# Cross-attention with a ternary feed-forward on one core: the residual laid out two rows a partition, and the stores that leave from it

## The chip, the core and the metric

The kernel runs on one core of a Trainium2 chip. The metric is device time in microseconds (us) of that core; the times are medians of several runs. Where a duration of one instruction is meant, it comes from one profiled execution. The engines are named as in the profile: PE (TensorE), PEld (its weight loads), DVE (VectorE), ACT (ScalarE), POOL (GpSimd) and SP, whose queue issues every transfer of this kernel.

## What is computed

There are B = 16 batches of SQ = 112 rows, D = 256 wide, and a context of SK = 375 rows a batch; everything is float32. Cut to what matters:

```python
def reference(x, ctx, Wq, bq, Wk, bk, Wv, bv, weight, gamma, beta):
    q = layernorm(x) @ Wq.T + bq;  k = ctx @ Wk.T + bk;  v = ctx @ Wv.T + bv
    x = x + softmax(q @ k.T) @ v                       # x1, the residual
    xn = layernorm(layernorm(x)) * gamma + beta
    scale = max(|xn|) / 127                            # one maximum over all 16 batches
    xq = round(xn / scale) * scale
    wq = alpha * sign(weight) * (|weight| > 0.7 * mean(|weight|))
    return x + xq @ wq.T
```

The one maximum over everything cuts the kernel in two: no output row can be finished before the last batch's normalised rows are known.

## The kernel before

**Loop over batches.** Up to about 87 us the kernel goes through the 16 batches: scores, softmax, context product, value projection. The line that matters here is L722: DVE adds the attention result to x + bv and leaves the residual of batch b in `x1_sb[:, b, :]`, a tile of 112 partitions (one row of a batch a partition) by 16 batches by 256 values. It raises `x1_ready`. `x_sb`, which held the input, is read for the last time for a batch before that (its row sums and its normalisation, and POOL's addition of bv at L256), and is used again for the output: `out_sb = x_sb` (L94). L575 or L753 normalises the residual to z, L422 transposes z on PE, L583 or L859 applies gamma and beta into `y_t`, and L759 takes the largest absolute value of a unit.

**The end.** After the last batch's transpose (L422 for batch 15) and its maximum, L501 and L504 spread the maximum over partitions, L865 to L873 make the scale, and then the output is worked off in nine pieces of the list `PIECES` (L48): two single batches, then seven pairs. For each piece

- ACT (L647) or, for pieces 0 and 2, DVE (L878) rounds `y_t` into `y_r`. The rounded values are read as float16 halves of float32 words (`y_q`, L98), so neighbouring rows lie 4 bytes apart.
- PE first takes a rounding offset off (`take_off_offset`, L429, two matmuls a batch). The first four pieces' are issued ahead, between the transposes of batches 14 and 15 (L493 to L495); those of pieces 6, 7 and 8 come in the piece loop.
- PE multiplies the rounded rows by the weights (L519, two matmuls a batch). The rows are the stationary operand, so that each piece's product lies in PSUM with one row of the batch a partition and a pair's two batches side by side, 512 values.
- DVE (`finish`, L884) scales it, adds the residual from `x1_sb`, writes `out_sb` and raises `finished`.
- SP (L234) waits for `finished` and stores the piece. A partition of a pair holds one row of each of two batches, which lie apart in the output, so a pair leaves as 224 rows of 1 KB.

SP's queue is in program order: all loads, whose slots are freed by PE (L191, L195), and then the nine stores. Its last load is issued when PE has finished the context product of batch 11.

Of the kernel before, what the change touches and what calls it, by code (L numbers as in the profile page):

```python
# [22 lines left out]
def cross_attention_then_ternary_ffn(nc, x, ctx, ctx_t, wqk, wvf, bv, out):  # L23
    B, SQ, D = x.shape
    SK = ctx.shape[1]
    KD = D // P
    KT = 3
    TP = SK // KT
    assert SK == KT * TP and TP <= P and D == KD * P and SQ <= P and B == 16
    ROWS = B * SQ  # L30
    W2 = KD * D
    TP16 = TP - TP % 16

# [11 lines left out]
    UNITS = [(0, 2), (2, 4), (4, 6), (6, 8), (8, 10), (10, 12), (12, 14), (14, 15), (15, 16)]  # L45
    Z_ON_DVE = 15

    PIECES = [(0, 1), (1, 2)] + [(b, b + 2) for b in range(2, B, 2)]  # L48
    ROUND_BY = {"dve": (0, 2), "act": (1, 3, 4, 5, 6, 7, 8)}
    EARLY = 4  # L50

# [9 lines left out]
    with ExitStack() as stack:  # L61
        def sb(name, shape, dt=F32):
            return stack.enter_context(nc.sbuf_tensor(name, shape, dt))
# [4 lines left out]
        def sem(name):  # L68
            return stack.enter_context(nc.semaphore(name))
# [23 lines left out]
        x_sb = sb("x_sb", [SQ, B, D])  # L93
        out_sb = x_sb  # L94
        x1_sb = sb("x1_sb", [SQ, B, D])
        y_t = sb("y_t", [P, KD, ROWS])
        y_r = sb("y_r", [P, KD, ROWS])
        y_q = y_r[:, :, :].bitcast(F16).rearrange("p k (s h) -> p k s h", h=2)[:, :, :, 0]  # L98
        ctx_t_sb = sb("ctx_t_sb", [P, RT, KD * SK])
        ctx_sb = sb("ctx_sb", [TP, RC, KT * D])  # L100

# [4 lines left out]
        probs = sb("probs", [SQ, 2, SK])  # L106
        probs_t = sb("probs_t", [TP, 2, KT * SQ])
        o_hi, o_lo = sb("o_hi", [P, 2, KD * SQ], F32R), sb("o_lo", [P, 2, KD * SQ], F32R)
# [11 lines left out]
        w_q = sb("w_q", [P, KD, D], F16)  # L120
# [8 lines left out]
        ps_tail = [ps_sc[0], ps_sc[1], ps_pt, ps_o, ps_q, ps_xn, ps_z, ps_att, ps_sc[0]]  # L129
# [22 lines left out]
        att_in_psum, xbv_ready, x1_ready = sem("att_in_psum"), sem("xbv_ready"), sem("x1_ready")  # L152
# [7 lines left out]
        max_in_psum, max_step, inv_ready, out_scale_ready = sem("max_in_psum"), sem("max_step"), sem("inv_ready"), sem("out_scale_ready")  # L160
        rounded = {"act": sem("rounded_act"), "dve": sem("rounded_dve")}
        finished, ffn_in_psum, stored = sem("finished"), sem("ffn_in_psum"), sem("stored")

        def at_least(eng, semaphore, n):
            if n > 0:
                eng.wait_ge(semaphore, n)

        def after_piece(semaphores, by, n):
            name = next(e for e, pieces in by.items() if n in pieces)
            return semaphores[name], by[name].index(n) + 1  # L170
# [12 lines left out]
        @block.sync  # L183
        def _(sp):
            def load_x(n):
                lo, hi = X_PARTS[n]
                sp.dma_start(x_sb[:, lo:hi, :], x[lo:hi].rearrange("b s d -> s b d")).then_inc(x_in[n], 16)

            def load_ctx_t(b):

                at_least(sp, scores_ready, b - RT + 1)  # L191
                sp.dma_start(ctx_t_sb[:, b % RT, :], ctx_t[b]).then_inc(ctx_t_in[b % RT], 16)

            def load_ctx(b):
                at_least(sp, o_in_psum, b - RC + 1)  # L195
                sp.dma_start(ctx_sb[0:TP16, b % RC, :], ctx_rows[b][0:TP16, :]).then_inc(ctx_in[b % RC], 16)
                sp.dma_start(ctx_sb[TP16:TP, b % RC, :], ctx_rows[b][TP16:TP, :]).then_inc(ctx_in[b % RC], 16)

            load_x(0)

            sp.dma_start(wqk_sb[:, W2 + D:], wqk[:, W2 + D:]).then_inc(wk_in[1], 16)
            sp.dma_start(wqk_sb[:, D:W2], wqk[:, D:W2]).then_inc(wq_in[1], 16)
            sp.dma_start(wqk_sb[:, W2:W2 + D], wqk[:, W2:W2 + D]).then_inc(wk_in[0], 16)
            sp.dma_start(wqk_sb[:, 0:D], wqk[:, 0:D]).then_inc(wq_in[0], 16)
            load_x(1)
            load_ctx_t(0)
            load_x(2)
            load_ctx_t(1)
            load_ctx(0)
            load_x(3)  # L210
            sp.dma_start(wv_sb[:, :], wvf[:, 0:W2]).then_inc(wv_in, 16)
            load_ctx_t(2)
            load_ctx(1)
            sp.dma_start(bv_all[:, :], bv.partition_broadcast(SQ)).then_inc(bv_in, 16)
            load_x(4)
            load_ctx_t(3)
            load_ctx(2)
            load_ctx_t(4)
            load_ctx(3)
            load_x(5)  # L220
            sp.dma_start(wf_sb[:, :], wvf[:, W2:2 * W2 + 2 * KD]).then_inc(wf_in, 16)
            load_ctx_t(5)
            load_ctx(4)
            load_ctx_t(6)
            load_ctx(5)
            load_x(6)
            load_ctx_t(7)
            for b in range(6, B):
                load_ctx(b)
                if b + 2 < B:  # L230
                    load_ctx_t(b + 2)
            for n, (lo, hi) in enumerate(PIECES):
                sp.wait_ge(finished, n + 1)
                sp.dma_start(out[lo:hi].rearrange("b s d -> s b d"), out_sb[:, lo:hi, :]).then_inc(stored, 16)  # L234
            sp.wait_ge(stored, 16 * len(PIECES))

        @block.gpsimd
# [56 lines left out]
        def _(pe):  # L294
# [57 lines left out]
            def transpose_probs(b):  # L352
# [4 lines left out]
                for j in range(KT):  # L357
                    last = nc.tensor.transpose(ps_pt[0:TP, j * SQ:(j + 1) * SQ], probs[:, b % 2, j * TP:(j + 1) * TP],  # L358
                                               ident[0:SQ, 0:SQ])
# [65 lines left out]
            def take_off_offset(n):  # L425
                lo, hi = PIECES[n]
                for k in range(KD):
                    for b in range(hi - lo):
                        nc.tensor.matmul(ps_tail[n][0:SQ, b * D:(b + 1) * D], minus_offset[:, :], w_q[:, k, :],  # L429
                                         start=(k == 0 and b == 0), stop=False, skip_group_check=True)  # L430
# [5 lines left out]
            for k in (1, 0):  # L436
                pe.wait_ge(wk_in[k], 16)
                for m in range(KD):
                    last = nc.tensor.matmul(ps_att[:, m:m + 1], wk_sb[:, k, m * P:(m + 1) * P], bq_sb[:, k:k + 1],  # L439
                                            start=(k == 1 and m == 0), stop=(k == 0), skip_group_check=True)  # L440
# [4 lines left out]
                for m in range(KD):  # L445
                    last = nc.tensor.matmul(ps_sc[m][:, 0:D], wq_sb[:, k, m * P:(m + 1) * P], wk_sb[:, k, :],  # L446
                                            start=(k == 1), stop=(k == 0))
# [59 lines left out]

            for n, (lo, hi) in enumerate(PIECES):
                if n in (6, 7):

                    pe.wait_ge(max_step, 2)
                    take_off_offset(n)
                if n == 8:
                    pe.wait_ge(finished, 1)
                    take_off_offset(n)
                pe.wait_ge(*after_piece(rounded, ROUND_BY, n))
                for b in range(lo, hi):
                    for k in range(KD):
                        last = nc.tensor.matmul(ps_tail[n][0:SQ, (b - lo) * D:(b - lo + 1) * D],  # L519
                                                y_q[:, k, b * SQ:(b + 1) * SQ], w_q[:, k, :],  # L520
                                                start=False, stop=(b == hi - 1 and k == KD - 1), skip_group_check=True)
                last.then_inc(ffn_in_psum, 1)

        @block.scalar
        def _(act):
# [119 lines left out]
            for n in ROUND_BY["act"]:  # L645
                cols = slice(PIECES[n][0] * SQ, PIECES[n][1] * SQ)
                nc.scalar.activation(y_r[:, :, cols], y_t[:, :, cols], ACT.Identity,  # L647
# [3 lines left out]
        def _(dve):  # L651
# [224 lines left out]
            def round_piece(n):  # L876
                cols = slice(PIECES[n][0] * SQ, PIECES[n][1] * SQ)
                nc.vector.tensor_scalar(y_r[:, :, cols], y_t[:, :, cols], act_inv[:, :], ROUND, ALU.mult, ALU.add)\  # L878
                  .then_inc(rounded["dve"], 1)

            def finish(n):
                lo, hi = PIECES[n]
                dve.wait_ge(ffn_in_psum, n + 1)
                nc.vector.scalar_tensor_tensor(out=out_sb[:, lo:hi, :].rearrange("p b d -> p (b d)"), scalar=out_scale[0:SQ, :],  # L884
                                               in1=x1_sb[:, lo:hi, :].rearrange("p b d -> p (b d)"),
                                               in0=ps_tail[n][0:SQ, 0:(hi - lo) * D],
                                               op0=ALU.mult, op1=ALU.add).then_inc(finished, 1)

# [4 lines left out]
            for n in range(len(PIECES)):  # L893
                finish(n)
# [32 lines left out]
```

## Times and profile before

| | us |
|---|---|
| median of 3 runs | 104.21 (103.86 to 106.05) |
| the profiled execution's own time | 104.28 |
| its span, first to last instruction | 102.3 |
| PE busy | 94.0 (92% of the span) |
| DVE busy | 69.6 (68%) |
| ACT busy | 55.6 (54%) |
| POOL busy | 29.0 (28%) |

The profiled execution's time is 1.98 us more than its span; this lies around the span. Busy shares are averages over the loop, in which PE does nearly everything, and an end of about 12 us, in which the limits differ from stretch to stretch.

### The profile page before, as it was taken

Reading aid. Unit: us, or ns where it says so; the run is one execution under the profiler, and the core shown is the slowest. Engines: PE = TensorE matmul, PEld = TensorE weight load, DVE = VectorE, ACT = ScalarE, POOL = GpSimd, SP = SyncE. Lnnn points to the kernel's source line nnn. Section 1 sums busy time; section 2 is a strip of 40 time slices with the busy share of each in tenths; the row PEclk is TensorE's granted clock in tenths of the full one; section 3 lists DMA queues with packets and bytes.
Section 4 is the critical chain, followed back from the end, with each engine's and each line's share of the span. In section 5 each row is a group of like instructions: output and inputs, shape, how many; then the busy total and the mean of one; then the engine's idle time right before and its main releaser. Section 6 shows DMA issues by size and latency. Waiting matters only on the chain.

```text
span 102.3 us, 1976 instructions
## 1 busy us (share of the span) xinstructions
PE 94.0 (92%) x626; PEld 81.1 (79%) x626; DVE 69.6 (68%) x233; ACT 55.6 (54%) x135; POOL 29.0 (28%) x52
## 2 busy tenths in 40 slices
PE   5999989999999999999999999999999998577930
PEld 5886759978879797889798797979789797566920
DVE  0423377648849599992698797529898677879960
ACT  5003346455666845862797558267835856519800
POOL 3202020426326354434033433302326332200000
PEclk9999999999999999999999999999999999999999
DMA  2999999999999998484419458330400000000895
GB/s 59 237 296 264 288 278 287 291 248 335 278 228 283 246 238 251 115 275 152 148 12 293 136 166 236 96 119 10 150 0 0 0 0 3 10 0 8 236 293 180
DMA packets 9610, 17.25 MB, mean 169 GB/s; under 512 B 1088, under 2 KB 5296, under 8 KB 9600
## 3 DMA queue, kind: packets, MB, share of 16 engines
q1 hardware_dynamic: 9600, 17.13, 60.3%
q8 instruction: 5, 0.08, 0.3%
q14 instruction: 5, 0.04, 0.2%
HBM read 15.29 MB, written 1.84 MB: 167 GB/s over the span
## 4 chain that ended last, share of the span: by engine, by line
PE 90%; DVE 3%; ACT 2%; issue 1%; DVEq 0%
PE ps_o L373 20%; PE ps_sc L348 20%; PE ps_att L391 11%; PE ps_pt L358 6%; PE ps_sc L446 4%; PE ps_xn L311 3%; PE ps_q L325 3%; PE ps_z L422 3%; PE ps_z L297 2%; PE ps_q L336 2%; PE ps_xn L336 2%; PE ps_xn L325 2%; PE ps_att L439 2%; PE ps_sc L519 1%; PE ps_sc L429 1%; PE ps_att L404 1%
## 5 line engine op out<-in xcount | busy, mean ns | idle before, releaser
L373 PE MATMUL ps_o<-probs_t,ctx_sb 125*128 125x112 f32 x186 | 23.2, 274 | 0.0
L348 PE MATMUL ps_sc<-ctx_t_sb,q_t 128*112 128x375 f32 x64 | 22.9, 479 | 0.0
L373 PEld LDWEIGHTS ps_o<-probs_t,ctx_sb 125*128 125x128 f32 x186 | 22.3, 192 | 0.0
L256 POOL TENSOR_TENSOR x_sb<-x_sb,bv_all 112x256 f32<-112x256 f32 x16 | 11.6, 729 | 25.9 <-DVE neg_max L693 25.9
L262 POOL TENSOR_TENSOR rstd<-ve,minus_half 112x1 f32<-112x1 f32 x16 | 8.8, 549 | 18.7 <-DVE ve L737 18.7
L553 ACT ACTIVATE probs<-ps_sc,neg_max 112x375 f32<-112x375 f32 x16 | 9.2, 572 | 8.9 <-DVE neg_max L693 8.9
L348 PEld LDWEIGHTS ps_sc<-ctx_t_sb,q_t 128*112 128x112 f32 x64 | 10.1, 177 | 4.6 <-ACT q_t L546 0.4
L693 DVE TENSOR_REDUCE neg_max<-ps_sc 112x1 f32<-112x375 f32 x16 | 8.7, 544 | 6.5 <-PE ps_sc L348 6.5
L575 ACT ACTIVATE z<-x_sb,shift,rstd 112x256 f32<-112x256 f32 x15 | 9.1, 609 | 3.5 <-DVE shift L744 3.5
L242 POOL TENSOR_TENSOR rstd<-ve,minus_half 112x2 f32<-112x2 f32 (+1 forms) x9 | 6.5, 727 | 14.4 <-DVE ve L663 14.4
L706 DVE TENSOR_TENSOR o_lo<-ps_o,o_hi 128x224 fp32r<-128x224 f32 x15 | 5.7, 383 | 6.8 <-ACT o_hi L568 6.7
L391 PE MATMUL ps_att<-wv_hi,o_hi 128*112 128x256 f32 x30 | 9.9, 410 | 0.0
L655 DVE BATCH_NORM_STATS2 stats<-x_sb 112x6 f32<-112x256 f32 x16 | 6.3, 411 | 3.8 <-DMA x_sb<-x 3.8
L583 ACT ACTIVATE y_t<-ps_z,wf_sb,gamma_n 128x224 f32<-128x224 f32 (+1 forms) x17 | 8.0, 522 | 1.2 <-PE ps_xn L422 0.7
L358 PE MATMUL ps_pt<-ident,probs 112*125 112x112 f32 x48 | 8.1, 277 | 0.5 <-ACT probs L553 0.5
L568 ACT CAST o_hi<-ps_o 128x224 fp32r<-128x224 f32 x15 | 5.2, 346 | 6.1 <-PE ps_o L373 6.0
L722 DVE SCALAR_TENSOR_TENSOR x_sb<-ps_att,inv_sum,x_sb 112x256 f32<-112x256 f32 x16 | 7.6, 474 | 0.9 <-PE ps_att L404 0.6
L391 PEld LDWEIGHTS ps_att<-wv_hi,o_hi 128*112 128x112 f32 x30 | 5.1, 175 | 3.7
L561 ACT COPY probs_t<-ps_pt 125x336 f32<-125x336 f32 x16 | 7.2, 448 | 1.6 <-PE ps_pt L358 1.6
L671 DVE TENSOR_SCALAR xn<-x_sb,mv,rstd 112x256 f32<-112x256 f32 x16 | 6.0, 410 | 2.1 <-POOL rstd L242 2.1
L729 DVE BATCH_NORM_STATS2 stats<-x_sb 112x6 f32<-112x256 f32 x16 | 6.8, 427 | 0.5
L358 PEld LDWEIGHTS ps_pt<-ident,probs 112*125 112x125 f32 x48 | 6.6, 188 | 0.6 <-ACT probs L553 0.6
(150 smaller groups left out, 168.6 us busy)
## 6 DMA issues: line engine op xcount, KB each, us to landing
ctx_t_sb<-ctx_t SPq DMA_DIRECT2D x16, 375.0 KB, 6.5
ctx_sb<-ctx SPq DMA_DIRECT2D x16, 336.0 KB
out<-x_sb SPq DMA_DIRECT2D x7, 224.0 KB, 3.0
x_sb<-x SPq DMA_DIRECT2D x2, 448.0 KB, 11.4
x_sb<-x SPq DMA_DIRECT2D x3, 224.0 KB, 6.6
ctx_sb<-ctx SPq DMA_DIRECT2D x16, 39.0 KB
wqk_sb<-wqk SPq DMA_DIRECT2D x3, 128.0 KB, 2.4
wf_sb<-wvf SPq DMA_DIRECT2D x1, 258.0 KB, 14.0
```

The source lines that it names most:

```text
L256: nc.gpsimd.tensor_tensor(x1_sb[:, b, :], x_sb[:, b, :], bv_all[:, :], ALU.add).then_inc(xbv_ready, 1)
L262: nc.gpsimd.tensor_tensor(rstd2[:, b:b + 1], ve2[:, b:b + 1], minus_half[:, 0:1], ALU.pow).then_inc(rstd2_ready, 1)
L348: last = nc.tensor.matmul(ps_sc[b % 2][0:SQ, 0:SK], q_t[:, g % 2, k, q_cols(b)], ctx_t_sb[:, b % RT, k * SK:(k + 1) * SK], start=(k == 0), ...
L358: last = nc.tensor.transpose(ps_pt[0:TP, j * SQ:(j + 1) * SQ], probs[:, b % 2, j * TP:(j + 1) * TP], ident[0:SQ, 0:SQ])
L373: last = nc.tensor.matmul(to, ctx_sb[:, b % RC, j * D + m * P:j * D + (m + 1) * P], probs_t[:, b % 2, j * SQ:(j + 1) * SQ], start=(j == 0) ...
L391: last = nc.tensor.matmul(ps_att[0:SQ, 0:D], o[:, b % 2, k * SQ:(k + 1) * SQ], w[:, k, :], start=(i == 0 and k == 0), stop=(i == 2 and k = ...
L553: nc.scalar.activation(probs[:, b % 2, :], ps_sc[b % 2][0:SQ, 0:SK], ACT.Exp, bias=neg_max[:, b:b + 1], accum_out=row_sum[:, b:b + 1]).the ...
L561: nc.scalar.copy(probs_t[:, b % 2, :], ps_pt[0:TP, 0:KT * SQ]).then_inc(probs_t_ready, 1)
L575: nc.scalar.activation(z[:, b % 2, :], x1_sb[:, b, :], ACT.Identity, bias=shift2[:, b:b + 1], scale=rstd2[:, b:b + 1]).then_inc(z_ready, 1)
L583: last = nc.scalar.activation(y_t[:, k, lo * SQ:hi * SQ], ps_z[:, k * n:(k + 1) * n], ACT.Identity, bias=beta[:, k:k + 1], scale=gamma_n[: ...
L693: nc.vector.tensor_reduce(neg_max[:, b:b + 1], ps_sc[b % 2][0:SQ, 0:SK], AX.X, ALU.max, negate=True).then_inc(neg_max_ready, 1)
L722: nc.vector.scalar_tensor_tensor(out=x1_sb[:, b, :], in0=ps_att[0:SQ, 0:D], scalar=inv_sum[:, b:b + 1], in1=x1_sb[:, b, :], op0=ALU.mult, ...
```

## The change

The pieces are reordered and the pairs get another layout:

- `PIECES` becomes batch 14 alone, then the pairs (0,2), (2,4) to (12,14), then batch 15 alone. The lists of who rounds which piece are unchanged, and so is the loop that takes off the first four offsets early.
- After the loads SP copies, for each of the seven pairs, the residual from `x1_sb` to `out_sb` inside the chip, once `x1_ready` says that both batches are there. Four transfers a pair, 28 in all: the even and the odd rows of each batch, 56 rows of 1 KB each. After it, partition p of the pair's tile holds rows 2p and 2p+1 of the 224 rows of the pair.
- The product of a pair takes every second row as its stationary operand (`lo * SQ + r : hi * SQ : 2`), so that its two halves in PSUM are rows 2p and rows 2p+1. Neighbouring values of the operand now lie 8 bytes apart.
- `finish` of a pair adds the residual from `out_sb` in place; the first one waits for all 28 copies.
- The store of a pair takes 2 KB from each of 112 partitions to consecutive places of the output.

```diff
+        def pair_rows(lo):
+            return out_sb[:, lo:lo + 2, :]
...
-    PIECES = [(0, 1), (1, 2)] + [(b, b + 2) for b in range(2, B, 2)]
+    PAIRS = [(b, b + 2) for b in range(0, B - 2, 2)]
+    PIECES = [(B - 2, B - 1)] + PAIRS + [(B - 1, B)]
...
+            for lo, hi in PAIRS:
+                sp.wait_ge(x1_ready, hi)
+                for b in range(lo, hi):
+                    at = (b - lo) * SQ // 2
+                    for odd in range(2):
+                        sp.dma_start(pair_rows(lo)[at:at + SQ // 2, odd, :], x1_sb[odd::2, b, :]).then_inc(x1_relaid, 16)
             for n, (lo, hi) in enumerate(PIECES):
                 sp.wait_ge(finished, n + 1)
-                sp.dma_start(out[lo:hi].rearrange("b s d -> s b d"), out_sb[:, lo:hi, :]).then_inc(stored, 16)
+                if (lo, hi) in PAIRS:
+                    sp.dma_start(out[lo:hi].rearrange("b (p r) d -> (b p) (r d)", r=2),
+                                 pair_rows(lo).rearrange("p r d -> p (r d)")).then_inc(stored, 16)
+                else:
+                    sp.dma_start(out[lo:hi].rearrange("b s d -> s b d"), out_sb[:, lo:hi, :]).then_inc(stored, 16)
...
-                for b in range(lo, hi):
+                rows = hi - lo
+                for r in range(rows):
                     for k in range(KD):
-                        last = nc.tensor.matmul(ps_tail[n][0:SQ, (b - lo) * D:(b - lo + 1) * D],
-                                                y_q[:, k, b * SQ:(b + 1) * SQ], w_q[:, k, :],
-                                                start=False, stop=(b == hi - 1 and k == KD - 1), skip_group_check=True)
+                        last = nc.tensor.matmul(ps_tail[n][0:SQ, r * D:(r + 1) * D],
+                                                y_q[:, k, lo * SQ + r:hi * SQ:rows], w_q[:, k, :],
+                                                start=False, stop=(r == rows - 1 and k == KD - 1), skip_group_check=True)
...
                 dve.wait_ge(ffn_in_psum, n + 1)
+                residue = pair_rows(lo) if (lo, hi) in PAIRS else x1_sb[:, lo:hi, :]
+                if n == 1:
+                    dve.wait_ge(x1_relaid, 16 * 4 * len(PAIRS))
                 nc.vector.scalar_tensor_tensor(out=out_sb[:, lo:hi, :].rearrange("p b d -> p (b d)"), scalar=out_scale[0:SQ, :],
-                                               in1=x1_sb[:, lo:hi, :].rearrange("p b d -> p (b d)"),
+                                               in1=residue.rearrange("p b d -> p (b d)"),
```

## Rows read from the trace of the kernel before

**Rows 1.** The page: DMA share in 40 slices of the span, in tenths.

```profile
DMA  2999999999999998484419458330400000000895
```

**Rows 2.** Chain of waits from 84 us: start, us, what.

```profile
89.32 0.44 PE ps_o L429 x4
...
89.76 0.10 PE ps_z L422
...
98.16 0.75 DVE x_sb L884
```

**Rows 3.** Timeline, 84 to 92.7 us: start, us, engine, line, count.

```profile
88.28 0.60 PE L429 MATMUL ps_sc<-w_q,minus_offset 128*112 128x256 f16 x4
...
88.48 0.78 ACT L583 ACTIVATE y_t<-ps_z,wf_sb,gamma_n 128x112 f32<-128x112 f32 x2 [0.50 <-PE ps_z L422]
...
88.82 0.41 DVE L753 TENSOR_SCALAR z<-x_sb,mv,rstd 112x256 f32<-112x256 f32 x1 [0.20 <-POOL rstd L262]
...
89.59 0.26 PE L422 MATMUL ps_z<-ident,z 112*128 112x112 f32 x1
```

**Rows 4.** Timeline of the pieces, 92 to 99 us, ACT, PE and DVE.

```profile
92.28 0.57 ACT L647 ACTIVATE y_r<-y_t,round_c,act_inv 128x224 f32<-128x224 f32 x1 [1.84 <-DVE act_inv L873]
...
92.75 0.75 ACT L647 ACTIVATE y_r<-y_t,round_c,act_inv 128x448 f32<-128x448 f32 x1
...
92.60 0.45 DVE L878 TENSOR_SCALAR y_r<-y_t,act_inv 128x448 f32<-128x448 f32 x1
...
93.20 0.48 DVE L884 SCALAR_TENSOR_TENSOR x_sb<-ps_sc,out_scale,x_sb 112x256 f32<-112x256 f32 x1 [0.16 <-PE ps_sc L519]
...
93.99 0.74 DVE L884 SCALAR_TENSOR_TENSOR x_sb<-ps_pt,out_scale,x_sb 112x512 f32<-112x512 f32 x1
...
97.29 0.75 DVE L884 SCALAR_TENSOR_TENSOR x_sb<-ps_att,out_scale,x_sb 112x512 f32<-112x512 f32 x1
...
97.52 0.60 PE L519 MATMUL ps_sc<-w_q,y_r 128*112 128x256 f16 x4
```

**Rows 5.** Line L234, the stores: durations ns, first and last start; landings.

```profile
L234 SPq DMA_DIRECT2D out<-x_sb x9: 317/392/501, 93.7 to 98.9; - x9
...
DMA to landing us min/median/max: 1.9/2.9/3.1
```

**Rows 6.** DMA issues from 94.3 to 94.8 us: the first pair, KB, us to landing.

```profile
out<-x_sb SPq DMA_DIRECT2D x1, 224.0 KB, 2.6
```

**Rows 7.** Line L61, the end of the program: SP's branch after its last wait.

```profile
L61 SPq COMPARE_BRANCH  x1: 33/33/33, 102.0 to 102.0; - x1
```

**Rows 8.** Timeline of SP's queue: the first and last of the opening issues, the last load.

```profile
0.74 0.38 SPq L187 DMA_DIRECT2D x_sb<-x  x1
...
13.01 0.43 SPq L192 DMA_DIRECT2D ctx_t_sb<-ctx_t  x1
...
71.57 1.55 SPq L197 DMA_DIRECT2D ctx_sb<-ctx  x1
```

**Rows 9.** DMA queues, 71.5 to 73.2 us: packets, MB, share of 16 engines.

```profile
q8 instruction: 1, 0.02, 4.2%
```

**Rows 10.** Timeline of DVE, 81.5 to 82.2 us: the residual of batch 13.

```profile
81.92 0.47 DVE L722 SCALAR_TENSOR_TENSOR x_sb<-ps_att,inv_sum,x_sb 112x256 f32<-112x256 f32 x1
```

**Rows 11.** Line L722, all residuals: ns min/median/max, first and last start.

```profile
L722 DVE SCALAR_TENSOR_TENSOR x_sb<-ps_att,inv_sum,x_sb x16: 461/471/484, 23.2 to 86.7; 112x256 f32<-112x256 f32 x16
```

**Rows 12.** Lines L519 and L429: weight loads, ns min/median/max.

```profile
L519 PEld LDWEIGHTS ps_sc<-w_q,y_r x8: 128/132/133, 92.7 to 97.7; 128*112 128x112 f16 x8
...
L429 PEld LDWEIGHTS ps_sc<-w_q,minus_offset x8: 128/130/132, 88.2 to 97.3; 128*112 128x112 f16 x8
```

**Rows 13.** Stretches: length, busy of PE, PEld, DVE, ACT, POOL, clock, DMA share, GB/s.

```profile
48.00:49.00 1.00, 1.00 (x10) 0.91 (x9) 0.00 (x0) 0.41 (x2) 0.00 (x0) 1.00 0.93 299
...
96.50:97.00 0.50, 0.50 (x7) 0.50 (x6) 0.50 (x2) 0.26 (x1) 0.00 (x0) 1.00 0.82 240
...
99.00:99.50 0.50, 0.00 (x0) 0.00 (x0) 0.00 (x0) 0.00 (x0) 0.00 (x0) 1.00 1.04 318
```

More of the change, by code:

```diff
@@ L28, in cross_attention_then_ternary_ffn @@
     TP = SK // KT
+    assert SQ % 2 == 0
     assert SK == KT * TP and TP <= P and D == KD * P and SQ <= P and B == 16
@@ L162, in cross_attention_then_ternary_ffn @@
         finished, ffn_in_psum, stored = sem("finished"), sem("ffn_in_psum"), sem("stored")
+        x1_relaid = sem("x1_relaid")
         def at_least(eng, semaphore, n):
```

## The prediction

> **What bounds the kernel now.** I read the page first, for its slices: the transfer engines are idle from about 74 us to 92 us and busy in the last three slices only [rows 1]. So the copies have an empty stretch to run in, and the stores crowd at the end. Then the chain of waits from 84 us: the offset matmuls L429 stand on it directly ahead of the transpose of batch 15, and its last link is DVE's L884 [rows 2]. Then the timeline of the end, to see who paces whom, the stores by their landing times, the stretches for what the transfer engines move, and SP's queue.
>
> The end has three parts. Up to 92.28 one chain makes the scale. From 92.6 to 98.9 the pieces pass ACT, PE and DVE; a pair's finish starts every 0.66 us (from 93.99 to 97.29 in five steps), the last one at 98.16, where DVE had waited 0.21 us for PE (97.29 + 0.66 = 97.95) [rows 2, 4]. After that nothing computes: the last store is issued at 98.9 and SP goes on at 102.0 [rows 5, 7]. A single that meets an empty queue lands after 1.9 us [rows 5]. The first pair takes 2.6 us [rows 6], the last 3.1 us [rows 5]: 0.5 us more in six steps, so a pair arrives every 0.66 us and drains in about 0.74 us. The end is set by DVE's pace, plus a backlog of transfers, plus a landing.
>
> **The change, part by part.** All sums are against the profiled execution: span 102.3 us, 1.98 us around it, 104.28 us together; the median of the runs shown is 104.21, 0.07 less.
>
> *Offsets taken off early.* The loop takes the first four pieces. These were single, single, pair, pair: 12 matmuls. They become single and three pairs: 14. The 12 run from 88.28 to 89.59, where the transpose of batch 15 starts: 0.11 us each [rows 3]. That transpose's inputs are ready earlier: z at 88.82 + 0.41 = 89.23, and the PSUM place at 88.48 + 0.78 = 89.26 [rows 3]. So PE itself is late there, nothing covers the two more, and everything behind shifts by 2 x 0.11 = **+0.22 us**. All matmuls together are as many as before: the last piece's offset, now two instead of four, falls at the end.
>
> *Rounding order.* ACT's first piece is now a pair. Before, a single took 92.28 to 92.75 in the cadence; a pair takes 0.75 by itself and is done at 92.28 + 0.75 = 93.03 [rows 4]. PE takes four matmuls with 0.60 us from the first's start to the last's end [rows 4], so with 0.04 us between engines the first pair is in PSUM at 93.67. Later pairs come 0.18 us later from ACT than before; PE's last piece ends at about 97.9 instead of 98.1, as two offset and two product matmuls are gone from it (4 x 0.11, less the 0.18). DVE hides all that, as follows.
>
> *DVE.* Batch 14's finish starts at 93.20 as the single's did, behind DVE's own rounding [rows 4]. The first pair's starts at 93.70 and seven pairs at 0.66 follow: the seventh starts at 97.66 and ends 0.74 later at 98.40, the last single starts at 98.32 and ends 0.48 later, at 98.80. Before, the end was 98.16 + 0.75 = 98.91. Gain **0.11 us**. Reading the residual from another tile with the same shape costs nothing by any row here.
>
> *Copies inside the chip.* 28 transfers are issued on SP behind the last load, free at 71.57 + 1.55 = 73.12 [rows 8]. The nearest row for many issues in a line is the opening: 27 from 0.74 to 13.44, 0.47 us each, with the transfer engines full [rows 8]. 28 x 0.47 = 13.2, so the last is out at 86.3, and with a single's 1.9 us down at 88.2. The last pair's residual (batch 13) is there at 82.4 [rows 10], when by this pace 20 of the 28 are issued, so that this wait costs SP nothing. The first user is DVE's finish of the first pair, at 93.9 with the shift: 5.7 us of cover. Behind SP's waits stand only the stores, the first due at 93.9. Bounds: 0 if covered; the dear end is the rival below. Transfers beside compute: DVE's L722 takes 461 to 484 ns over the whole loop, with the transfer engines full and idle [rows 1, 11]; I take 0.
>
> *Strided weights.* From 2 bytes apart (L429) to 4 bytes (L519) a load goes from 130 to 132 ns [rows 12]. The change goes to 8. Lower bound 0; upper bound a doubled pace of the pairs' matmuls (rival). I take 0, as the row one doubling away costs nothing.
>
> *Stores.* The same bytes, 112 rows of 2 KB instead of 224 of 1 KB for a pair, and the last store is half as large. With the shift the seventh pair's is issued at 98.40 + 0.02 + 0.22 = 98.64, the last single's at 99.04. Cheap end: no backlog; the single lands at 99.04 + 1.9 = 100.94, the pair at 98.64 + 2.6 = 101.24, which then decides. Dear end: 2 KB drains like 1 KB; the pair lands at 98.64 + 3.1 = 101.74 and the single's bytes, half of 0.74, follow: 102.11. Which is nearer? A stretch of loads in rows of about 3 KB moved 299 GB/s at a share of 0.93, so 321 at full share; the stores of 1 KB moved 318 at 1.04, so 306 [rows 13]. That speaks for little gain by row length. But at 96.5 the engines were only 0.82 busy although stores were waiting [rows 13], which speaks for a cost of the many small rows. I take the middle, **101.7** instead of 102.0. The Trainium skill, DMA: Bandwidth & Descriptors, section "Why small descriptors are slow (HBM only)", puts a fixed cost of about 3 cycles on each packet beside one for each 32 bytes. By it 35 cycles a KB become 33.5, an estimate of 4% less: 0.71 us a pair, a pair landing after 2.9 us, the end at 101.9 and the time at 104.1. No row shows stores of 2 KB.
>
> *Sum.* Landing 101.7, plus the 0.27 us that lie between it and the end of the span now (102.3 less 102.03, where 98.93 + 3.1 puts the landing): span 101.97, time 103.95; taken to the median, 103.9. Its own range goes from 101.24 to 102.11: 103.4 to 104.3.
>
> **Rivals.**
>
> *The copies come late (slower).* If an issue takes over 0.67 us, DVE's first pair waits: (93.92 - 1.9 - 73.12) / 28 = 0.675. The semaphore asks for all 28, so every finish and every store then queues behind. At 0.75 us the copies are down at 73.12 + 21.0 + 1.9 = 96.0, 2.1 us late: 106.0. For it: one issue did take 1.55 us [rows 8]. Against: code was being fetched just then [rows 9], and 27 issues in a line took 0.47. If the copies did not overlap at all, 28 landings of 1.9 us would end at 126 and the time would be near 136; that the opening's 27 are issued in 12.7 us, less than 27 landings, excludes it for the loads. The Trainium skill, DMA: Bandwidth & Descriptors, section "Rules for kernel authors", says that transfers under 64 KB pay mostly overhead and should be joined; a copy moves 56 KB, so the page speaks for this rival.
>
> *Code loading hits the stores (slower).* The same 1.55 us, 1.1 more than its like, in the stretch of nine stores gives 105.0. For it: SP's program grows by 28 transfers, and one such stall stands in its queue. Against: one in 58 issues, and a fetch may fall among the copies, where it is hidden.
>
> *Weight loads at 8 bytes pace PE (slower).* If a pair's four matmuls took 0.88 instead of 0.44, PE would end at 93.07 + 7 x 0.88 + 0.88 (two offsets) + 0.22 + 0.40 = 100.7, DVE at 101.2, and with the shift, a landing of 1.9 and 0.27 the span is 103.6: 105.6. Against: rows 12.
>
> *The backlog vanishes (faster).* Stores of 2 KB drain faster than DVE makes them, and even the pair's landing falls below 2.6 us, towards the 1.9 of the single: end at 99.04 + 1.9 = 100.94 to 101.2, 103.1 to 103.4. For it: the 0.82. Against: the loads' rate. No row of the tail gives more than this, as DVE's pace is unchanged.
>
> **How the numbers follow.** Forecast 0.60 (103.4 to 104.3), vanished backlog 0.16, code loading 0.08, strided weights 0.07, late copies 0.06, something unseen 0.03. The range from 103.1 to 105.2 takes in the first three, 0.84. 2%, about what a measurement of this kernel can tell from no change, is 2.1 us: below 102.1 or above 106.3. No case worked out gets below 102.1: faster 0.04 for the unseen. Slower than 106.3 is late copies at about 0.76 us an issue and more, or two of the dear cases at once: 0.06. Same 0.90.
>
> **What would show it.** In the profile after: the transpose of batch 15 starts 0.22 us later; L519's weight loads stay at 132 ns; the first pair's finish starts at about 93.9 and its wait names PE, not a transfer; 28 issues end near 86 us; pairs land 2.6 to 3.1 us after issue and the last single some 2 to 3 us. The prediction is wrong if DVE waits for the copies, if a pair's matmuls spread over more than 0.5 us, or if a store of 2 KB rows lands in clearly under 2.3 or over 3.1 us.

## The result and the profile after

The changed kernel takes 107.47 us (median of 5 runs, 105.95 to 109.05) against 104.21: a ratio of 1.024, with an interval of 1.018 to 1.030. It is slower, and the range of 103.1 to 105.2 missed it. Repeated beside another set of runs it gave 106.89 against 104.53, a ratio of 1.026 (1.018 to 1.033). Some executions run slower than the others of their kernel by one or more per cent; the ratios and their intervals leave these out and the medians don't, so that a ratio is not quite the quotient of the medians.

The profiled execution took 109.05 us, 1.6 us above the median. Its opening loads are 1.1 us longer than those in the trace of before: its first residual starts at 24.29 us, that of before at 23.20. In the thirteen profiled executions of this study the first residual starts between 22.3 and 24.6 us, and the last one 63.53 to 63.55 us later in every one. So I compare the traces from the start of the last residual on: 86.74 us before, 87.83 after. From there the span runs 15.56 us before and 19.47 after, 3.91 us more; in the trace of the repetition it runs 19.55. The medians differ by less, 3.3 us here and 2.4 in the repetition, so these two traces show more of the loss than a typical run has.

The page's DMA slices, which answer to [rows 1]: the empty stretch of before is filled at 2 to 3 tenths, up to the stores and past the place where they began before.

```profile
DMA  2999999999999999979054854405222223223694
```

The chain of waits from 70 us of the changed kernel (start, us, what), which answers to [rows 2]. Instead of PE's offsets and DVE's last finish it now runs along SP's issues of the copies (L247), 15 of them in a line, then a copy's landing, then DVE's finishes. (The profile goes back from the first of the 15 to a residual; but SP issues copies from 73.11 on with hardly a pause, so that this chain really begins at the last load.)

```profile
83.50 0.75 SPq L247
...
91.79 1.18 SPq L247
...
95.39 0.75 SPq L247
...
96.18 2.11 DMA x_sb<-x_sb
...
98.38 1.41 DVE x_sb L909 x2
```

The timeline of SP's queue, which answers to [rows 8]:

```profile
72.66 0.40 SPq L206 DMA_DIRECT2D ctx_sb<-ctx  x1
73.11 23.81 SPq L247 DMA_DIRECT2D x_sb<-x_sb  x28
96.97 0.53 SPq L254 DMA_DIRECT2D out<-x_sb  x1
99.16 4.27 SPq L251 DMA_DIRECT2D out<-x_sb  x7
103.50 0.41 SPq L254 DMA_DIRECT2D out<-x_sb  x1
```

and the copies' line L247 by itself (ns of an issue, min/median/max; first and last start):

```profile
L247 SPq DMA_DIRECT2D x_sb<-x_sb x28: 745/746/1512, 73.1 to 96.2; - x28
```

An issue takes 0.746 us where most loads and stores take 0.31 to 0.55 (single ones over a microsecond, as the last load of before with its 1.55 [rows 8]). The 28 take until 96.9, the last lands 2.11 us after its start. Batch 14's store, whose data DVE had at 94.99, left only at 96.97, behind the copies.

The timeline of DVE and PE at the end, which answers to [rows 3, 4]: the last residual, batch 15's transpose, the first finish, the first pair's with its wait, the last single's.

```profile
87.83 0.48 DVE L744 SCALAR_TENSOR_TENSOR x_sb<-ps_att,inv_sum,x_sb 112x256 f32<-112x256 f32 x1 [0.56 <-PE ps_att L424]
...
90.90 0.26 PE L442 MATMUL ps_z<-ident,z 112*128 112x112 f32 x1
...
94.51 0.48 DVE L909 SCALAR_TENSOR_TENSOR x_sb<-ps_sc,out_scale,x_sb 112x256 f32<-112x256 f32 x1 [0.16 <-PE ps_sc L541]
...
98.38 0.75 DVE L909 SCALAR_TENSOR_TENSOR x_sb<-ps_sc,out_scale,x_sb 112x512 f32<-112x512 f32 x1 [3.39 <-DMA x_sb<-x_sb]
...
103.00 0.47 DVE L909 SCALAR_TENSOR_TENSOR x_sb<-ps_sc,out_scale,x_sb 112x256 f32<-112x256 f32 x1
```

DVE stands 3.39 us for the copies; from there it runs without a gap. A weight load of a pair's rows (L541) is longer than those of [rows 12]:

```profile
L541 PEld LDWEIGHTS ps_pt<-w_q,y_r x4: 179/179/180, 94.8 to 95.1; 128*112 128x112 f16 x4
```

The stores' landings, which answer to [rows 5], for the pairs' line L251:

```profile
DMA to landing us min/median/max: 2.3/2.7/3.0
```

and for the singles' line L254:

```profile
DMA to landing us min/median/max: 2.1/2.7/3.4
```

### The profile page after: what moved, and what is told of

It reads as the page before. It is cut to its first block, busy times and chain, and to the rows that moved or that the text cites. A ratio compares the mean times of both kernels' runs of the same rounds, so it can differ in the third digit from the quotient of the medians.

```text
span 107.3 us, 2005 instructions
## 1 busy us (share of the span) xinstructions
PE 95.1 (89%) x626; PEld 82.3 (77%) x626; DVE 69.6 (65%) x233; ACT 55.6 (52%) x135; POOL 29.0 (27%) x52
## 4 chain that ended last, share of the span: by engine, by line
PE 74%; SPq 11%; DVE 6%; DMA 2%; issue 2%; DVEq 1%; ACT 1%
PE ps_sc L368 20%; PE ps_o L393 17%; SPq L247 11%; PE ps_att L411 9%; PE ps_pt L378 5%; DVE x_sb L909 4%; PE ps_sc L466 3%; PE ps_xn L331 3%; PE ps_q L345 3%; PE ps_z L317 2%; PE ps_q L356 2%; PE ps_xn L356 2%; PE ps_z L442 2%; PE ps_xn L345 2%; DMA x_sb<-x_sb 2%
## 5 line engine op out<-in xcount | busy, mean ns | idle before, releaser
L368 PE MATMUL ps_sc<-ctx_t_sb,q_t 128*112 128x375 f32 x64 | 23.6, 492 | 0.0
L393 PEld LDWEIGHTS ps_o<-probs_t,ctx_sb 125*128 125x128 f32 x186 | 22.3, 192 | 0.0
L368 PEld LDWEIGHTS ps_sc<-ctx_t_sb,q_t 128*112 128x112 f32 x64 | 10.6, 185 | 4.8 <-issue 0.6
```

The source lines that it names most:

```text
L368: last = nc.tensor.matmul(ps_sc[b % 2][0:SQ, 0:SK], q_t[:, g % 2, k, q_cols(b)], ctx_t_sb[:, b % RT, k * SK:(k + 1) * SK], start=(k == 0), ...
L393: last = nc.tensor.matmul(to, ctx_sb[:, b % RC, j * D + m * P:j * D + (m + 1) * P], probs_t[:, b % 2, j * SQ:(j + 1) * SQ], start=(j == 0) ...
```

## The experiments

The theory: the copies are issued too slowly, SP is late with them, and DVE and the stores wait for SP. The first rival: the layout itself (strided weights, order, stores) costs it.

**The changed kernel again.** No edit.

> The changed kernel once more, beside the others on one chip. Both theories: 1 to 4% slower than before (105.5 to 108). The 28 issues take 0.75 us each and end at 96 to 97 us, DVE stands about 3.3 us before its first pair, waiting for a copy.

Measured: 106.89 us, ratio 1.026. The 28 issues end at 95.0 in a trace that starts 2.0 us earlier than the first one, and DVE waits 3.41 us for a copy. As expected by both, less what the opening takes.

**No copies.**

```diff
-            for lo, hi in PAIRS:
-                sp.wait_ge(x1_ready, hi)
...
-                residue = pair_rows(lo) if (lo, hi) in PAIRS else x1_sb[:, lo:hi, :]
-                if n == 1:
-                    dve.wait_ge(x1_relaid, 16 * 4 * len(PAIRS))
+                residue = x1_sb[:, lo:hi, :]
```

> The changed kernel without the 28 copies and the wait for them (the pairs' residual is added in the old layout, so this part of the result is left out); order of pieces, strided weights and stores of 2 KB stay. Theory 'the copies are issued too late': DVE's finishes start at 93.4 and run on without a gap, and the time falls by about 3.3 us to 104.0 to 105.0, within 1% of before. Rival 'the new layout itself costs it' (strided weight loads, order, stores): 106 or more, as with the copies.

Measured: 104.81 us, ratio 1.0040 (1.0001 to 1.0079). The loss is gone but for 0.4%: order, strided weights and stores of 2 KB don't cost it. Its DVE timeline, with no gap between the first finish and the last:

```profile
86.09 0.48 DVE L737 SCALAR_TENSOR_TENSOR x_sb<-ps_att,inv_sum,x_sb 112x256 f32<-112x256 f32 x1 [0.56 <-PE ps_att L417]
...
92.77 1.37 DVE L900 SCALAR_TENSOR_TENSOR x_sb<-ps_sc,out_scale,x_sb 112x256 f32<-112x256 f32 x2 [0.16 <-PE ps_sc L534]
...
94.06 0.74 DVE L900 SCALAR_TENSOR_TENSOR x_sb<-ps_pt,out_scale,x_sb 112x512 f32<-112x512 f32 x1
...
98.01 0.47 DVE L900 SCALAR_TENSOR_TENSOR x_sb<-ps_sc,out_scale,x_sb 112x256 f32<-112x256 f32 x1
```

**The order of the pieces alone**, with stores of 1 KB.

```diff
-    PIECES = [(0, 1), (1, 2)] + [(b, b + 2) for b in range(2, B, 2)]
+    PIECES = [(B - 2, B - 1)] + [(b, b + 2) for b in range(0, B - 2, 2)] + [(B - 1, B)]
```

> The kernel before with only the order of the pieces changed (batch 14, seven pairs, batch 15); no copies, stores of 1 KB rows, weights as before. By the prediction's terms +0.22 (two more early offsets) and -0.11 (DVE): 104.3, and the last single behind the backlog lands in about 3.3 us. If 2 KB rows drain faster than 1 KB rows, this is 0.4 us or more slower than the run without copies; if the bytes alone set the drain, the two agree within 0.2.

Measured: 104.82 us, ratio 1.0044 (1.0005 to 1.0083). It agrees with the run without copies within 0.01 us, so that rows of 2 KB bring nothing that the time shows, with intervals of 0.4% to either side. From the last residual the span runs 16.11 us without copies and 16.08 here. The drain of the stores over 5.5 us, in the same place of the end (columns as in [rows 13]), first without copies (2 KB):

```profile
95.00:100.50 5.50, 2.50 (x23) 2.25 (x22) 3.49 (x6) 1.33 (x3) 0.00 (x0) 1.00 0.90 288
```

and with the order alone (1 KB):

```profile
96.84:102.34 5.50, 2.43 (x23) 2.19 (x21) 3.42 (x6) 1.31 (x3) 0.00 (x0) 0.97 0.94 282
```

288 against 282 GB/s, 2% more. The engines are a little less busy with it, 0.90 against 0.94.

**Early copies.** The same 28 copies, in a function `copy_pair` with the same wait for `x1_ready`; those of four pairs stand between the loads and the others behind the last one.

```diff
...
             for b in range(6, B):
                 load_ctx(b)
                 if b + 2 < B:
                     load_ctx_t(b + 2)
-            for lo, hi in PAIRS:
+                if b % 2 == 1:
+                    copy_pair(b - 7, b - 5)
+            for lo, hi in PAIRS[5:]:
+                copy_pair(lo, hi)
```

> The changed kernel with the copies of the first five pairs issued among the loads, two batches behind the residual, and eight after the last load. Theory 'the copies are issued too late': 20 of the 28 issues fall into SP's waits of the loop, the last copies are issued by 87 us and land by 89, DVE waits for none, and the time is that of the run without copies within 0.4 us: 104.0 to 105.2. Rival 'traffic or layout costs it': as slow as the changed kernel, 105.5 to 108.

Measured: 105.64 us in 4 runs, ratio 1.0146 (1.0086 to 1.0205), more than expected, although DVE waits for no copy. The trace's opening was among the longest, 24.54 us. So it was run again, with more rounds:

> Early copies once more, five rounds, because its four runs stood 0.8 us above the run without copies although its trace shows no wait for a copy and its loop from the first to the last residual takes the same 63.5 us. Theory 'spread of the opening loads': the median comes to within 0.6% of before. Rival 'issues among the loads cost': 1.0% to 1.5% again, and the loop or the opening is longer in this trace too.

Measured: 104.44 us in 12 runs, ratio 0.9967 (0.9933 to 1.0001). The loop again takes 63.55 us, with all 28 copies issued in it: they delay nothing there. SP's queue in this trace:

```profile
61.95 3.20 SPq L213 DMA_DIRECT2D x_sb<-x_sb  x4
...
72.35 13.20 SPq L213 DMA_DIRECT2D x_sb<-x_sb  x12
93.95 0.34 SPq L258 DMA_DIRECT2D out<-x_sb  x1
94.83 4.27 SPq L255 DMA_DIRECT2D out<-x_sb  x7
```

and the copies' line L213 (ns, min/median/max):

```profile
L213 SPq DMA_DIRECT2D x_sb<-x_sb x28: 745/752/882, 35.2 to 84.8; - x28
```

An issue costs the same, but the last is out at 85.6 and the first store leaves as soon as DVE has it. That shows that the copies' place in SP's queue was the loss, and neither their traffic nor the layout: from the last residual on the two traces of the early copies run 15.93 and 16.24 us, that without copies 16.11 and that of the change 19.47. The times say so less sharply. The two series of this same kernel give 1.0146 and 0.9967, with intervals that don't meet, so that something that differs between series is worth nearly 2% here, and an interval within one series doesn't take it in. For the profiled execution of the first series it is the opening, 24.54 us against 23.20 before; for the others it isn't shown.

**A semaphore for each pair.** Is the wait for all 28 the loss, or SP's queue?

```diff
-                if n == 1:
-                    dve.wait_ge(x1_relaid, 16 * 4 * len(PAIRS))
+                if (lo, hi) in PAIRS:
+                    dve.wait_ge(x1_relaid[n - 1], 16 * 4)
...
```

`x1_relaid` is a list of seven semaphores here, and SP's copies of pair i raise the i-th.

> The changed kernel with a semaphore for each pair: DVE's finish of a pair waits for that pair's four copies instead of all 28. SP still issues the copies behind the loads until about 96 us and the stores behind them. If the semaphore for all 28 is the whole loss, the time falls to that of early copies, 104.5 to 105. If SP's queue is the loss, DVE runs ahead for six pairs but the first store still leaves at about 97 us (less by what the opening takes), the seven or eight finished pieces then go out in a burst at the drain of about 285 GB/s (1.84 MB in 6.4 us), and the time is about 105.5 to 106.5.

Measured: 105.25 us, ratio 1.0085 (1.0038 to 1.0132). That lies between the two numbers expected; the trace shows both at work. Its last residual starts at 88.10, the last copy's issue ends at 97.68, and the first store leaves behind it:

```profile
72.93 1.73 SPq L206 DMA_DIRECT2D ctx_sb<-ctx  x1
74.70 22.98 SPq L247 DMA_DIRECT2D x_sb<-x_sb  x28
97.72 0.53 SPq L254 DMA_DIRECT2D out<-x_sb  x1
98.31 4.77 SPq L251 DMA_DIRECT2D out<-x_sb  x7
103.12 0.46 SPq L254 DMA_DIRECT2D out<-x_sb  x1
```

DVE no longer waits (its first pair starts 7.3 us after the last residual, as without copies), but the first store leaves 9.62 us after it, against 6.97 before (93.71 less 86.74) and 7.20 without copies (93.29 less 86.09). So the wait for all 28 and the stores' place behind the copies both cost. By the times the wait made more than half of the loss, and the stores' place, with the 0.4% that the run without copies has too, the 0.85% that are left. By the traces from the last residual on, 18.20 us here against 19.47 in the change and 16.11 without copies, it made less than half. But this execution took 108.08 us, 2.8 above its median, and the last load's issue took 1.73 us in it, against 0.40 in the trace of the change, so that its copies start 13.40 us ahead of the last residual instead of 14.72. With these 1.32 us taken off it would run 16.9 us, an estimate from the two traces that agrees with the times. The exact shares stay open.

**What an issue costs.** Other forms of copy, one for each pair, and one store of two halves.

```diff
...
+                        if i == 1:
+                            sp.dma_start(to[at:at + 56, odd, :], x1_sb[56 * odd:56 * odd + 56, b, :]).then_inc(x1_relaid, 16)
+                        if i == 2:
+                            sp.dma_start(to[at:at + 48, odd, :], x1_sb[odd:odd + 95:2, b, :]).then_inc(x1_relaid, 16)
+                        if i == 3 and b == lo:
+                            sp.dma_start(to[0:64, odd, :], x1_sb[0:64, b, :]).then_inc(x1_relaid, 16)
+                        if i == 3 and b != lo:
+                            sp.dma_start(to[64:112, odd, :], x1_sb[64:112, b, :]).then_inc(x1_relaid, 16)
+                    if i == 4:
+                        sp.dma_start(to[:, b - lo, :], x1_sb[:, b, :]).then_inc(x1_relaid, 16)
+                    if i == 6:
+                        sp.dma_start(to[at:at + 56, :, :], x1_sb[56 * (b - lo):56 * (b - lo) + 56, lo:hi, :]).then_inc(x1_relaid, 16)
+                if i == 5:
+                    sp.dma_start(to, x1_sb[:, lo:hi, :]).then_inc(x1_relaid, 16)
...
```

> The changed kernel with another form of copy for each pair, to see what makes an issue take 0.75 us instead of the 0.31 to 0.49 us of loads and stores (the residual of pairs 1 to 6 is laid out wrongly, so their result is left out); the store of one pair goes in two of 56 partitions. Theory 'both ends in the chip': every form takes 0.7 us or more, also 48, 64 and 112 partitions. Rival '56 partitions': 48, 64 and 112 partitions take 0.3 to 0.45 us, and the two stores of 56 partitions take 0.7 too. Rival 'every second partition': only the forms that step over partitions take 0.7. Rival 'number of rows': the time grows with the rows, 112 rows of 1 KB about twice 56.

Measured, ns of an issue (min/median/max): 56 rows by steps of two as in the change; 56 neighbouring rows; 48 rows by steps of two; 64 rows; 48 neighbouring rows; 112 rows of 1 KB; 56 rows of 2 KB; 112 rows of 2 KB; and a store of 56 rows to the output.

```profile
L248 SPq DMA_DIRECT2D x_sb<-x_sb x4: 746/754/888, 73.2 to 75.7; - x4
L250 SPq DMA_DIRECT2D x_sb<-x_sb x4: 746/746/747, 76.5 to 78.9; - x4
L252 SPq DMA_DIRECT2D x_sb<-x_sb x4: 563/584/600, 79.7 to 81.5; - x4
L254 SPq DMA_DIRECT2D x_sb<-x_sb x2: 594/596/598, 82.2 to 82.8; - x2
L256 SPq DMA_DIRECT2D x_sb<-x_sb x2: 555/576/596, 83.4 to 84.5; - x2
L258 SPq DMA_DIRECT2D x_sb<-x_sb x2: 580/586/592, 85.1 to 85.7; - x2
L260 SPq DMA_DIRECT2D x_sb<-x_sb x2: 772/790/807, 87.0 to 87.8; - x2
L262 SPq DMA_DIRECT2D x_sb<-x_sb x1: 596/596/596, 86.4 to 86.4; - x1
L268 SPq DMA_DIRECT2D out<-x_sb x2: 329/353/377, 96.7 to 97.1; - x2
```

No single rival holds. A copy with both ends in the chip costs about 0.58 us to issue, whether it moves 48, 64 or 112 rows, of 1 or 2 KB (48 to 224 KB), by steps or not. With 56 rows it costs 0.17 to 0.2 more. A store of 56 rows costs 0.35, so that 56 by itself isn't dear. Why 56 rows cost more inside the chip stays open. With 21 copies, 11 of them at the lower price, the last issue ends at 88.6 and DVE waits for none (105.34 in the one run).

**Offsets later.** The early offsets' price, in three kernels: the kernel before with 8 instead of 12 early matmuls, the early copies with 6, and the order alone with 6.

```diff
-    EARLY = 4
+    EARLY = 3
...
             take_off_offset(5)
+            take_off_offset(3)
```

The kernels with 6 have `EARLY = 2` and take off both the third and the fourth piece's there.

> The kernel before with the fourth piece's offset taken off after the maximum has been sent round instead of ahead of batch 15's transpose: 8 early matmuls instead of 12. The prediction's term (0.11 us a matmul on the path, as long as PE is late there) gives up to 0.44 us, cut at 0.33 us because batch 15's z is ready only 0.33 us earlier: 0.3 us faster than before, 0.3%. Rival 'PE isn't the last to arrive there': no change.

> Early copies, and the offsets of two pairs (third and fourth piece) taken off after the maximum: 6 early matmuls instead of 14. By the same term 0.22 + 0.33 us, about 0.5 us faster than early copies alone. If the layout costs nothing else, it meets before within 0.3%; stores of 2 KB that drained faster would bring it below before.

> Early copies with 6 early offset matmuls again, beside its twin without the layout: 0.995 of before, within 0.4% of the last time.

> Reordered pieces without the layout (stores of 1 KB rows, no copies), and the same 6 early offset matmuls as the early copies with offsets. If rows of 2 KB drain faster to any use, this is 0.4 us or more slower than the early copies with offsets beside it; if the bytes set the drain, the two agree within 0.3 us, both about 0.3 us under before.

Measured: the kernel before with 8 early matmuls 104.44 us, ratio 0.9985 (0.9956 to 1.0014); early copies with 6: 104.18, ratio 0.9949 (0.9904 to 0.9995), and again 104.64, ratio 0.9951 (0.9904 to 0.9998), against medians of before that had moved to 104.6; the order alone with 6: 105.11, ratio 1.0060 (1.0011 to 1.0108). In the trace of the kernel before with 8 the first finish comes 6.30 us after the last residual (92.80 less 86.50), against 6.46 before: 0.16 us, half of what was expected, and no verdict in the times. With the early copies it comes after 6.30 us too (92.78 less 86.48), against 6.68 in both traces of the early copies with 14: 0.38 us of the 0.5 expected. The early copies with 6 have the lowest ratio of the study, 0.5% below before and hardly clear of no change, and less than the two series of the early copies lie apart. Their traces don't show it: from the last residual they run 15.92 and 15.82 us where before runs 15.56, after a loop of the same length. Where the times gain it isn't known.

The order alone with 6 was expected to tell whether 2 KB drains faster, and 0.4 us or more above the early copies with 6 was to be the sign of it. It came out 0.5 us above, but its trace lost 0.97 us to TensorE's clock, which the last section shows, and not every execution of it did. So this pair settles nothing about the drain; for that the pair of no copies and order alone stands, 16.11 and 16.08 us, 288 and 282 GB/s.

## Why the prediction was wrong

The step that failed is "Copies inside the chip": the price of an issue. I took 0.47 us from the opening, in whose 27 issues every transfer has one end outside the chip. The 28 copies took 0.85 us from start to start ((96.18 - 73.11) / 27, a pause and some longer issues among them), and so the last was out at 96.9 instead of 86.3 and down at 98.3 instead of 88.2. That they land after about 2 us (1.9 taken, 2.11 measured) was right. So the rival "The copies come late" happened, by the mechanism and at the place that it names, with an issue above its threshold of 0.675 us. It was given 0.06, because the opening's 0.47 stood as evidence against it, and no row of before shows an issue of this kind. The far bound, the one issue of 1.55 us, should have kept more weight than that. The Trainium skill, DMA: Bandwidth & Descriptors, section "Rules for kernel authors", which was named there, says that transfers under 64 KB pay mostly overhead and should be joined. It pointed the right way, though the overhead that counted was the issue's 0.746 us on SP and not the landing.

What the 3.91 us consist of, from the last residual on: 0.55 that the run without copies has too (16.11 less 15.56), 3.25 by which the first pair starts later than without copies (98.38 - 87.83 = 10.55, against 93.39 - 86.09 = 7.30, where 93.39 is the end of the group of two finishes less a pair's 0.75), and 0.11 at the end, about as much as the spans are rounded by. Of the 0.55 the offsets are 0.22 and a longer end behind DVE's last finish 0.33; the order alone has both.

The other steps:

- *Offsets, +0.22.* Right. Batch 15's transpose starts 90.90 - 87.83 = 3.07 us after the last residual, before 89.59 - 86.74 = 2.85 [rows 3].
- *Rounding order and DVE, -0.11.* Missed by 0.11. Without copies the last finish ends 98.48 - 86.09 = 12.39 us after the last residual, before 12.17: the 0.22 of the offsets and nothing gained. The first pair came 0.12 us later than reckoned, 0.05 of it by the strided weights.
- *Strided weights, 0.* Nearly right in what it does to the time, wrong in why: a load goes from 132 to 179 ns, and matmuls cover nearly all of it. A pair's product takes 0.60 us from start to end as before, with the next piece 0.44 us behind. DVE's second finish starts 0.63 us behind its first without copies and 0.58 with the order alone, and the 0.05 stays to the end of DVE's work (12.39 and 12.34 us after the last residual).
- *Stores.* The middle was taken; the dear end was right, and not dear enough. 2 KB drains 2% faster, not enough to keep up with DVE (224 KB in 0.66 us are 348 GB/s), and pairs land after 2.3 to 3.0 us instead of 2.6 to 3.1. The last single lands 3.3 us after its issue without copies (3.4 in the change), where the dear end gave it 3.07 (102.11 - 99.04) and the forecast 2.66. So the end after DVE's last finish is 3.72 us instead of 3.39. The order alone, with 1 KB, has 3.74, so that it is the order and not the layout that makes it longer. The forecast's estimate from the Trainium skill, DMA: Bandwidth & Descriptors, section "Why small descriptors are slow (HBM only)", was 4% for 2 KB rows and put the last landing at 101.9. Measured are 2%, 282 to 288 GB/s, and a last landing 3.3 us after its issue, which is later than 101.9 and further still from my middle.
- *Copies' traffic, 0.* Right: the loop takes 63.5 us with copies in it and without.

With 0.85 us an issue the rival's own sum has the copies down at 73.12 + 27 x 0.85 + 2.1 = 98.2, 4.3 us late, and the time at 108.2, where 107.47 was measured. The early copies are the forecast with that term gone. That their second series gives 0.9967 of before, where 103.9 against 104.21 is 0.997, is luck: the first series gave 1.0146, and in the two traces the span from the last residual on is 0.4 and 0.7 us longer than before, where the forecast's sum has it 0.33 shorter. What the forecast lacked beside the issue is the end of the stores and the 0.11 of DVE.

## What to carry to other kernels

Price an issue by a row of the same kind, with the same two ends; where there is none, put the threshold beside the farthest row and let it weigh. Put copies where their data come ready and the issuing queue waits anyway, not behind it all: here the same 28 copies cost 2.4 to 2.6% with all of them behind the loads, and with 16 of them among the loads DVE waits for none and the end is as long as without copies. An issue cost about as much for 224 KB as for 48, so that fewer and larger copies may be another way; no run tried them with this layout. And before a layout is paid for, look at what the bytes alone take: stores of 1 KB already ran at 282 of the 288 GB/s that 2 KB reach.

## What the runs showed of the hardware that was not expected

An issue of a copy inside the chip takes 0.56 to 0.6 us of SP, and 0.75 to 0.8 with 56 rows, against 0.31 to 0.55 for most loads and stores.

A weight load whose values lie 8 bytes apart takes 179 ns against 132 at 4 bytes and 130 at 2. The Trainium skill, SBUF — State Buffer, section "Door 1: The DMA port swizzle (why `[64,N]` ≈ `[32,N]`)", says that a 16-byte line needs two hits or more for full bandwidth. Values 8 bytes apart give just two. Here the load grew by a third all the same, and the measurement decides.

TensorE's clock can fall between the loop and the pieces. In the trace of the order alone with 6 early matmuls PE waited twice, 1.43 us for batch 14's z and, behind eight matmuls, 0.31 us, and the granted clock went from 1.00 to 0.50, that is from 2.4 to 1.2 GHz, from about 89.8 to 93.2 us (columns as in [rows 13]):

```profile
89.00:89.50 0.50, 0.50 (x6) 0.30 (x3) 0.30 (x2) 0.50 (x2) 0.24 (x1) 1.00 0.00 0
89.50:90.00 0.50, 0.19 (x2) 0.17 (x2) 0.43 (x2) 0.22 (x1) 0.00 (x0) 0.85 0.00 0
90.00:90.50 0.50, 0.50 (x4) 0.50 (x5) 0.30 (x2) 0.00 (x0) 0.00 (x0) 0.50 0.00 0
...
93.00:93.50 0.50, 0.50 (x5) 0.50 (x4) 0.47 (x4) 0.40 (x1) 0.00 (x0) 0.74 0.00 0
```

Its first finish came 7.27 us after the last residual, where the early copies with the same matmuls at full clock needed 6.30. The two waits alone don't decide it: they stand with the same 1.43 and 0.31 us in both traces of the early copies with 6, where the clock stayed at 1.00 through them. And not every execution of this kernel lost it there. The mean granted clock of this one is 0.982; five of the other eleven have 0.997 or more, which leaves no room for 3.4 us at half speed, and took 104.33 to 105.02 us. So whether the early offsets on the path keep the clock up stays open.
